# Normalising moved to ScalarE in the scan and in both expert layers, and the dispatch's first phase in two runs of 256 slots

## The chip, the cores and the metric

The kernel runs on one core of a Trainium2 chip. That core has TensorE for matrix products (PE in the profile, with its weight loads as PEld), VectorE (DVE), ScalarE (ACT), GpSimd (POOL) and SyncE (SP), which issues most transfers. The metric is the device time of one execution in microseconds (us); lower is better.

## The reference

The input x holds 2 sequences of 2048 tokens with 128 features. Four layers follow each other, each added to x: a state-space scan, a soft mixture of experts, a linear attention, and the same mixture of experts again. What matters here of the mixture of experts, for one sequence `b`:

```
x  = layernorm(x);  se = layernorm(slot_embeds) * scale      # 1024 slots (16 experts x 64)
logits[n, s] = x[n] . se[s]
dispatch = softmax of logits over the 2048 tokens n, for each slot
combine  = softmax of logits over the 1024 slots s, for each token
slots[s] = sum over n of dispatch[n, s] * x[n]
out[n]   = sum over s of combine[n, s] * expert(slots[s])
```

The slot embeddings are weights, so their normalised form is made once, while the scan runs.

## The kernel before

The program is one chain of stages: `front` and `ssm_scan` (the scan), `moe` ("moe1"), `linear_attention`, and `moe` ("moe2"). Every engine has its own instruction stream, written out in the order in which it runs; semaphores join the streams. A stage begins when the one before it has ended.

**The scan.** `ssm_scan` works through 16 tiles of 128 tokens, both sequences at once. Each engine runs a list of pieces for every tile, handed to `periods`; a piece made with `once(tile, work)` runs in one tile alone. VectorE multiplies the turned tokens (`weighted_x`, L1803), adds the residual (`residual`, L1812), makes the taps of the convolution (`taps`, L1826) and goes on from there. ScalarE applies the state's part (`state_part`, L1646, eight small instructions) and then waits for the taps before `x_tanh` (L1653). In the tiles 1 and 2 VectorE also normalises the slot embeddings, four blocks of 128 slots in each (`slots_normalise`, L1902), and in tile 3 it makes a small matrix and two columns (`fold_matrix`, L1909 to L1913), all between `weighted_x` and `residual`.

**The start of a mixture of experts.** 32 tiles of 128 tokens are normalised in 8 groups of 4 tiles (`Tokens`). Groups 0 and 1 are done by VectorE (L188), 2 and 3 by ScalarE (L195) and 4 to 7, the second sequence, by GpSimd (L202), which also splits every group into a high and a low 16-bit half (`split_on_gpsimd`, L209 and L210). TensorE transposes a group (L216), ScalarE copies its high half (`high`, L221) and VectorE subtracts the low half (`low`, L225).

**The dispatch.** It has four phases, one for each pair of a sequence and a half of the slots (512), and each phase has 16 steps, one for each tile of tokens. Step `n` makes logits of 128 tokens by 512 slots in three matmuls (L746 to L748, three steps ahead), ScalarE takes two exponentials of them, VectorE (or, in each third step, GpSimd) subtracts the high half of the exponentials from the whole (`low(n)`, L915 or L1043), and TensorE adds tokens times exponentials into the slots in three matmuls (`collect(n)`: L801, L802 and, after `low(n)`, L804). Transposes of the second sequence's groups stand in the steps 0, 2, 5 and 8 (`group_step`).

The exponent needs each slot's greatest logit first. A phase therefore needs 16 maxima: a matmul of 128 slots by 512 tokens (`max_logit`, L758) and its reduction on VectorE (`peak`, L897), with two banks between them, so that a matmul waits until the last but one reduction before it is done. After the sixteenth, VectorE joins the four chunks (L901), TensorE turns them into a row (`turn`, L785) and ScalarE writes the row beside the slots (`row`, L974). For phase 0 all 16 stand ahead of the first logits, with idle matmuls between (`keep_busy`, L780); those of later phases stand in the steps of the phase before, by `max_unit`.

## Time and profile before

| | us |
|---|---|
| median of 3 runs (905.29 to 906.51) | 906.06 |
| the profiled execution | 905.69 |
| its span, from the first instruction to the last | 904.0 |
| TensorE busy | 833.1 (92%) |
| VectorE busy | 654.8 (72%) |
| ScalarE busy | 606.0 (67%) |
| GpSimd busy | 446.9 (49%) |

The execution is 1.7 us longer than its span, which the records do not explain further. The engines take turns in setting the pace, so a share over the whole span says little about one stage: the scan's tiles stand at 36.6 to 231 us, moe1's start at 231 to 256 with its dispatch behind it, and moe2's start at 638 to 663.

### The profile page before, as it was taken

The numbers are of one execution on the slowest core, as the hardware profiler recorded it, in microseconds if no ns is written. First come the engines' busy times: TensorE is split into PE (matmuls) and PEld (weight loads), VectorE is DVE, ScalarE is ACT, GpSimd is POOL, SyncE is SP. The second block draws the span as 40 slices with busy tenths as digits, with TensorE's granted clock in tenths as the row PEclk, the third lists the DMA queues.
The fourth block names the chain that finished last, engine by engine and source line by source line (L and its number), as shares of the span: only waits on it lengthen the run. The fifth ranks groups of instructions, "written<-read, shape, count | busy, mean of one in ns | idle before, by whom it ended". The sixth has DMA issues, their size and how long they took to land. (4 is left out here: it accounts for less than half of the span.)

```text
span 904.0 us, 18096 instructions
## 1 busy us (share of the span) xinstructions
PE 833.1 (92%) x5945; PEld 542.9 (60%) x5945; DVE 654.8 (72%) x1557; ACT 606.0 (67%) x1328; POOL 446.9 (49%) x375
## 2 busy tenths in 40 slices
PE   6688899999789999989999999998789999989998
PEld 6567777777444444756666666665344444756665
DVE  5677877777666665678885599999766665678774
ACT  3675677776457767888887555543357767888887
POOL 3265788887762212322222589988662212322222
PEclk8797999999999999999999999999899999999999
DMA  6100111110000000000000000000000000000001
GB/s 154 36 18 18 36 35 35 50 37 18 1 1 1 1 1 0 2 1 2 2 1 1 1 2 0 0 0 1 0 1 1 1 1 1 2 2 25 24 19 31
DMA packets 22239, 12.78 MB, mean 14 GB/s; under 512 B 3300, under 2 KB 22168, under 8 KB 22168
## 3 DMA queue, kind: packets, MB, share of 16 engines
q1 hardware_dynamic: 17608, 10.28, 4.1%
q10 hardware_dynamic: 4560, 1.58, 0.8%
q8 instruction: 41, 0.67, 0.3%
q14 instruction: 30, 0.25, 0.1%
HBM read 9.76 MB, written 2.10 MB: 13 GB/s over the span
## 5 line engine op out<-in xcount | busy, mean ns | idle before, releaser
L630 POOL TENSOR_TENSOR moe_el<-moe_e,moe_eh 128x512 f16<-128x512 f32 x42 | 48.6, 1156 | 158.4 <-ACT moe_e L614 158.4
L1043 POOL TENSOR_TENSOR moe_el<-moe_e,moe_eh 128x512 f16<-128x512 f32 x42 | 48.5, 1155 | 154.6 <-ACT moe_e L988 154.6
L897 DVE TENSOR_REDUCE moe_mx<-moe_M 128x1 f32<-128x512 f32 x128 | 82.8, 684 | 35.3 <-PE moe_M L758 35.3
L611 ACT ACTIVATE moe_eh<-moe_L,sc 128x512 f16<-128x512 f32 x128 | 87.9, 687 | 26.9 <-PE moe_L L491 25.8
L985 ACT ACTIVATE moe_eh<-moe_L 128x512 f16<-128x512 f32 x128 | 76.3, 596 | 33.6 <-PE moe_L L748 33.6
L558 DVE TENSOR_REDUCE moe_comb_mx<-moe_M 128x1 f32<-128x512 f32 x112 | 75.5, 682 | 13.9 <-PE moe_M L466 13.9
L915 DVE TENSOR_TENSOR moe_el<-moe_L,moe_eh 128x512 f16<-128x512 f32 x86 | 58.2, 682 | 30.8 <-ACT moe_L L991 30.8
L2057 PE MATMUL att_CUM<-att_kv,upto 128*128 128x360 f32 (+1 forms) x192 | 78.3, 503 | 1.8 <-POOL att_kv L2143 0.7
L546 DVE TENSOR_TENSOR moe_el<-moe_L,moe_eh 128x512 f16<-128x512 f32 x86 | 59.0, 686 | 28.5 <-ACT moe_L L618 28.3
L2143 POOL TENSOR_TENSOR att_kv<-att_qk,att_vx 128x1152 f32<-128x1152 f32 x32 | 69.5, 2173 | 19.4 <-DVE att_qk L2170 17.3
L618 ACT ACTIVATE moe_L<-moe_L,sc 128x512 f32<-128x512 f32 x86 | 56.9, 662 | 2.8
L1725 POOL TENSOR_TENSOR ssm_pr<-ssm_dd,ssm_gm 128x1024 f32<-128x1024 f32 x16 | 37.8, 2365 | 34.9 <-DVE ssm_gm L1851 34.9
L804 PE MATMUL moe_A<-moe_el,moe_xh 128*128 128x512 f16 x128 | 48.6, 380 | 5.2 <-DVE moe_el L915 3.7
L513 PE MATMUL moe_A<-moe_eo,moe_eh 128*128 128x129 f16 x320 | 53.3, 220 | 0.0
L515 PE MATMUL moe_A<-moe_eo,moe_eh 128*128 128x128 f16 x320 | 53.3, 218 | 0.0
L991 ACT ACTIVATE moe_L<-moe_L 128x512 f32<-128x512 f32 x86 | 50.1, 582 | 2.7
L746 PE MATMUL moe_L<-seD,moe_xT 128*128 128x512 f16 x128 | 48.5, 379 | 1.8 <-DVE moe_xT L225 1.8
L2180 DVE TENSOR_TENSOR att_w<-att_CUM,att_qk 128x360 f32<-128x360 f32 (+1 forms) x96 | 47.3, 546 | 2.4 <-issue 1.7
L801 PE MATMUL moe_A<-moe_eh,moe_xh 128*128 128x512 f16 x128 | 48.6, 379 | 0.0
L489 PE MATMUL moe_L<-moe_xT,seD 128*128 128x512 f16 x128 | 48.5, 379 | 0.0
L491 PE MATMUL moe_L<-moe_xT,seD 128*128 128x512 f16 x128 | 48.5, 379 | 0.0
L748 PE MATMUL moe_L<-seD,moe_xT 128*128 128x512 f16 x128 | 48.5, 379 | 0.0
(373 smaller groups left out, 2590.3 us busy)
## 6 DMA issues: line engine op xcount, KB each, us to landing
ssm_ew<-in_Wg SPq DMA_DIRECT2D x16, 128.0 KB, 2.1
ssm_ew<-in_Wu SPq DMA_DIRECT2D x16, 128.0 KB, 2.2
ssm_ew<-in_Wd SPq DMA_DIRECT2D x16, 128.0 KB, 2.2
out<-x_res SPq DMA_DIRECT2D x16, 128.0 KB, 1.8
x_res<-in_x_dram ACTq DMA_DIRECT2D x4, 256.0 KB, 6.6
x_res<-in_x_dram SPq DMA_DIRECT2D x4, 256.0 KB, 5.9
se_nat<-in_slot_embeds ACTq DMA_DIRECT2D x1, 512.0 KB, 11.7
front_wp_nat<-in_in_proj_w SPq DMA_DIRECT2D x1, 384.0 KB, 9.4
```

The source lines that it names most:

```text
L513: nc.tensor.matmul(out, self.eh[:, r, tok], eo[:, b, k, DM:2 * DM + 1], start=(k == 0 and q == 0), stop=False, skip_group_check=True)
L515: nc.tensor.matmul(out[:, 0:P], self.eh[:, r, tok], eo[:, b, k, 0:DM], start=False, stop=False, skip_group_check=True)
L546: self.nc.vector.tensor_tensor(self.el[:, n % self.RING, :], self.LB[n % self.BANKS][:, :], self.eh[:, n % self.RING, :], ALU.subtract).th ...
L558: nc.vector.tensor_reduce(self.mx[:, s, h:h + 1], self.MB[i % 2][:, :], AX.X, ALU.max).then_inc(self.maxed, 1)
L611: nc.scalar.activation(self.eh[:, r, :], bank[:, :], ACT.Exp, bias=c.sc[:, k:k + 1]).then_inc(self.exp_hi, 1)
L618: nc.scalar.activation(bank[:, :], bank[:, :], ACT.Exp, bias=c.sc[:, k:k + 1]).then_inc(self.exp_done, 1)
L897: last = nc.vector.tensor_reduce(mx[:, j, c4:c4 + 1], MB[i % 2][:, :], AX.X, ALU.max).then_inc(maxed, 1)
L915: nc.vector.tensor_tensor(el[:, n % RING, :], LB[n % BANKS][:, :], eh[:, n % RING, :], ALU.subtract)\
L985: nc.scalar.activation(eh[:, n % RING, :], LB[n % BANKS][:, :], ACT.Exp).then_inc(exp_hi, 1)
L991: nc.scalar.activation(LB[n % BANKS][:, :], LB[n % BANKS][:, :], ACT.Exp).then_inc(exp_done, 1)
L2057: nc.tensor.matmul(CUM[n][:, 0:hi - lo], c.upto[:, :], kv[:, b, lo:hi], start=True, stop=True)\
L2143: nc.gpsimd.tensor_tensor(kv[:, b, :].rearrange("p (h e d) -> p h e d", h=AH, e=AE), k, v, ALU.mult)\
```

## The change

Three things change. In the scan, `slots_normalise` and `fold_matrix` become ScalarE's pieces, behind `state_part` and ahead of `x_tanh`; VectorE gets one small instruction, which multiplies the means by the negative scales in tile 0 and signals `se_rows`. In the mixture of experts, ScalarE normalises the groups 4 to 6 behind its four first copies and group 7 in step 6, and GpSimd normalises nothing. And phase 0 is cut in two runs of 256 slots, eight steps each: a step of it takes two token tiles, with matmuls of 256 columns. Only the eight maxima of the first run stand ahead of the first logits; the other eight stand in the steps 0 to 3, two in each, their turn in step 4 and their row in step 5. The maxima of phase 1, which stood in the steps 1 to 11, now stand in the steps 5 to 11.

```diff
     def wait_normalised(self, eng, g):
         if g < 2:
             eng.wait_ge(self.by_dve, g + 1)
-        elif g < self.HALF:
+        else:
             eng.wait_ge(self.by_act, g - 1)
-        else:
-            eng.wait_ge(self.by_pool, g - self.HALF + 1)
...
         def max_unit(p, k):
 
-            return k * 11 // OPS + (1 if p == 1 else 0)
+            return CHUNKS + 1 + k * 7 // OPS if p == 1 else k * 11 // OPS
 
         def max_ops(n):
 
             p, u = n // TILES + 1, n % TILES
-            return [(p, k) for k in range(OPS) if p < NP and max_unit(p, k) == u]
+            second = [(0, OPS // QUARTERS + 2 * n + k) for k in range(2)] if n < CHUNKS else []
+            return second + [(p, k) for k in range(OPS) if p < NP and max_unit(p, k) == u]
...
+        def parts(n):
+
+            p, t = n // TILES, n % TILES
+            if p:
+                h = PHASES[p][1]
+                return [(t, slice(0, 512), slice(h * 512, (h + 1) * 512), slice(0, 512))]
+            quarter = n // SPLIT
+            cols = slice(quarter * WIDTH, (quarter + 1) * WIDTH)
+            return [(PAIR * (n % SPLIT) + i, slice(i * WIDTH, (i + 1) * WIDTH), cols, cols) for i in range(PAIR)]
...
                 if n < BANKS:
-                    pe.wait_ge(tokens.xT_ready, tokens.HALF)
+                    pe.wait_ge(tokens.xT_ready, n + 1)
...
-            for k in range(OPS):
+            for k in range(OPS // QUARTERS):
                 max_logit(0, k)
                 keep_busy(2)
             turn(0)
...
+                if n == CHUNKS:
+                    turn(0, 1)
                 for p, k in max_ops(n):
                     max_logit(p, k)
...
             for g in range(tokens.HALF):
                 tokens.high(act, g, LB[g])
+            for g in range(tokens.HALF, tokens.NG - 1):
+                tokens.normalise_on_scalar(g)
             row(0)
...
+                if n == CHUNKS + 1:
+                    row(0, 1)
+                if n == CHUNKS + 2:
+                    tokens.normalise_on_scalar(tokens.NG - 1)
...
-            pool.wait_ge(tokens.rows.scales_ready, 1)
             for g in range(tokens.HALF):
-                tokens.normalise_on_gpsimd(tokens.HALF + g)
                 tokens.split_on_gpsimd(pool, g)
...
+            def slots_normalise(blocks):
+
+                def work():
+                    act.wait_ge(se_rows, 1)
+                    for j in blocks:
+                        last = nc.scalar.activation(se_nat[:, j, :], se_nat[:, j, :], ACT.Identity,
+                                                    scale=se_scale[:, j:j + 1], bias=se_mean[:, j:j + 1])
+                    last.then_inc(se_scaled, 1)
+                return work
...
-            periods(act, ((x_copy, 1), (first_tap, 1), (bc_copy, 1), (z_tanh, 1), (state_part, 0), (x_tanh, 1),
+            periods(act, ((x_copy, 1), (first_tap, 1), (bc_copy, 1), (z_tanh, 1), (state_part, 0),
+                          (once(1, slots_normalise(first)), 0), (once(2, slots_normalise(second)), 0),
+                          (once(3, fold_matrix), 0), (x_tanh, 1),
...
-            periods(dve, ((weighted_x, 0), (once(1, slots_normalise(first)), 0), (once(2, slots_normalise(second)), 0),
-                          (once(3, fold_matrix), 0), (residual, -1), (taps, 1), (z_gate, 1), (x_gate, 1),
+            periods(dve, ((weighted_x, 0), (residual, -1), (taps, 1), (z_gate, 1), (x_gate, 1),
```

The first place in the instruction order is ScalarE in tile 1 of the scan: `ssm_yo` is written by `state_part`, `ssm_th` by `x_tanh`, `ssm_dd` holds the decays. Before, and then in the change:

```order
L1646 ACTIVATE ssm_yo<-ssm_GB,ssm_ecum 128x64 x8
L1653 ACTIVATE ssm_th<-ssm_XB 128x512
L1661 ACTIVATE ssm_dd<-ssm_DB 128x512 x2
L1668 COPY ssm_bt<-ssm_CB 128x256
L1674 CAST ewh<-ssm_ew 128x768
```

```order
L1688 ACTIVATE ssm_yo<-ssm_GB,ssm_ecum 128x64 x8
L1751 ACTIVATE se_nat<-se_nat,ssm_se_mean,ssm_se_scale 128x128 x4
L1695 ACTIVATE ssm_th<-ssm_XB 128x512
L1703 ACTIVATE ssm_dd<-ssm_DB 128x512 x2
L1710 COPY ssm_bt<-ssm_CB 128x256
```

Four instructions that normalise slots now stand between the state's part and the tanh of the taps.

The second place is ScalarE at the start of a mixture of experts: `moe_tok_xn` is the normalised tokens, `moe_xT` the transposed high halves, `seD` the row beside the slots, `moe_eh` the first exponential. Before, and then in the change:

```order
L195 ACTIVATE moe_tok_xn<-x_res,moe_tok_shift,s 128x127 x8
L221 CAST moe_xT<-moe_L 128x512 x4
L974 ACTIVATE seD<-moe_M 1x512
L985 ACTIVATE moe_eh<-moe_L 128x512
L991 ACTIVATE moe_L<-moe_L 128x512
```

```order
L193 ACTIVATE moe_tok_xn<-x_res,moe_tok_shift,s 128x127 x8
L212 CAST moe_xT<-moe_L 128x512 x4
L193 ACTIVATE moe_tok_xn<-x_res,moe_tok_shift,s 128x127 x12
L1012 ACTIVATE seD<-moe_M 1x256
L1023 ACTIVATE moe_eh<-moe_L 128x512
```

Twelve normalising instructions now stand ahead of the row, and the row has half its columns.

The third place is TensorE in step 5 of the dispatch: `moe_L` are logits, `moe_A` takes the transposes and the slots' sums, `moe_M` the logits for maxima. Before, and then in the change:

```order
L746 MATMUL moe_L<-seD,moe_xT 128x512
L747 MATMUL moe_L<-selD,moe_xT 128x512
L748 MATMUL moe_L<-seD,moe_xT 128x512
L216 MATMUL moe_A<-ident,moe_tok_xn 128x128 x4
L758 MATMUL moe_M<-moe_xT,seZ 128x512 x2
L801 MATMUL moe_A<-moe_eh,moe_xh 128x512
L802 MATMUL moe_A<-moe_eh,moe_xh 128x512
L804 MATMUL moe_A<-moe_el,moe_xh 128x512
```

```order
L770 MATMUL moe_L<-seD,moe_xT 128x256
L771 MATMUL moe_L<-selD,moe_xT 128x256
L772 MATMUL moe_L<-seD,moe_xT 128x256
L207 MATMUL moe_A<-ident,moe_tok_xn 128x128 x4
L784 MATMUL moe_M<-moe_xT,seZ 128x512 x3
L830 MATMUL moe_A<-moe_eh,moe_xh 128x256
L831 MATMUL moe_A<-moe_eh,moe_xh 128x256
L830 MATMUL moe_A<-moe_eh,moe_xh 128x256
L831 MATMUL moe_A<-moe_eh,moe_xh 128x256
L834 MATMUL moe_A<-moe_el,moe_xh 128x256 x2
```

The step (of which three more half-width logits stand ahead of these rows) now has three maxima beside a transpose where it had two; step 8 has the same three, and the steps 6, 7 and 9 to 11 have two.

## Rows read from the trace of the kernel before

**Rows 1.** Stretches: length, busy us of PE, PEld, DVE, ACT, POOL, clock, DMA.

```profile
73.30:89.60 16.30, 13.23 (x71) 10.80 (x70) 13.22 (x22) 7.84 (x21) 9.15 (x7) 0.79 0.09 26
...
101.68:112.12 10.44, 9.99 (x71) 8.07 (x70) 7.67 (x17) 7.87 (x22) 9.07 (x7) 1.00 0.15 40
...
250.70:255.90 5.20, 3.62 (x18) 1.76 (x18) 1.33 (x3) 3.10 (x6) 5.03 (x8) 1.00 0.00 0
```

**Rows 2.** DVE in the scan by time: start, us, line, operation, [idle before, releaser].

```profile
104.92 0.42 DVE L1812 TENSOR_TENSOR x_res<-ssm_YB,x_res 128x256 f32 x1 [1.79 <-PE ssm_YB L1597]
...
198.82 0.42 DVE L1812 TENSOR_TENSOR x_res<-ssm_YB,x_res 128x256 f32 x1 [1.80 <-PE ssm_YB L1597]
```

**Rows 3.** PE in the scan by time: the transposes of tiles 1 and 4.

```profile
59.82 0.60 PE L1549 MATMUL ssm_TB<-ident,ssm_xg 128*128 128x128 f32 x4
...
101.68 0.60 PE L1549 MATMUL ssm_TB<-ident,ssm_xg 128*128 128x128 f32 x4
```

**Rows 4.** DVE groups by line and form: count, busy us, mean ns, idle before.

```profile
L1902 DVE TENSOR_SCALAR se_nat<-se_nat,ssm_se_mean,ssm_se_scale 128x128 f32<-128x128 f32 x8 | 9.8, 1278 | 0.0
...
L188 DVE TENSOR_SCALAR moe_tok_xn<-x_res,mean,s 128x127 f32<-128x127 f32 x16 | 4.3, 340 | 0.0
```

**Rows 5.** ACT by time: one tile of the scan, then moe1's start.

```profile
104.56 1.75 ACT L1646 ACTIVATE ssm_yo<-ssm_GB,ssm_ecum 128x64 f32<-128x64 f32 x8
108.00 0.60 ACT L1653 ACTIVATE ssm_th<-ssm_XB 128x512 f32<-128x512 f32 x1 [1.69 <-DVE ssm_XB L1826]
...
234.04 3.17 ACT L195 ACTIVATE moe_tok_xn<-x_res,moe_tok_shift,s 128x127 f32<-128x127 f32 x8
237.11 2.00 ACT L221 CAST moe_xT<-moe_L 128x512 f16<-128x512 f32 x4
249.31 0.59 ACT L974 ACTIVATE seD<-moe_M 1x512 f16<-1x512 f32 x1 [10.20 <-PE moe_M L785]
```

**Rows 6.** DVE at moe1's start by time.

```profile
238.17 9.82 DVE L897 TENSOR_REDUCE moe_mx<-moe_M 128x1 f32<-128x512 f32 x16 [2.20 <-PE moe_M L758]
...
248.11 2.47 DVE L225 TENSOR_TENSOR moe_xT<-moe_L,moe_xT 128x512 f16<-128x512 f32 x4
...
255.18 1.28 DVE L915 TENSOR_TENSOR moe_el<-moe_L,moe_eh 128x512 f16<-128x512 f32 x2
```

**Rows 7.** PE at moe1's start by time.

```profile
248.25 1.03 PE L785 MATMUL moe_M<-ident,moe_nmx 128*1 128x128 f32 x8 [0.79 <-DVE moe_nmx L901]
...
250.73 0.38 PE L746 MATMUL moe_L<-seD,moe_xT 128*128 128x512 f16 x1 [0.91 <-DVE moe_xT L225]
...
255.91 0.39 PE L804 MATMUL moe_A<-moe_el,moe_xh 128*128 128x512 f16 x1 [1.57 <-DVE moe_el L915]
```

**Rows 8.** PE by time: the last matmuls of the dispatch steps 11, 14 and 15.

```profile
277.29 0.38 PE L804 MATMUL moe_A<-moe_el,moe_xh 128*128 128x512 f16 x1
...
282.37 0.38 PE L804 MATMUL moe_A<-moe_el,moe_xh 128*128 128x512 f16 x1
...
283.67 0.38 PE L804 MATMUL moe_A<-moe_el,moe_xh 128*128 128x512 f16 x1
```

**Rows 9.** PE and DVE by time: the dispatch steps 5 and 6.

```profile
264.38 0.60 PE L216 MATMUL moe_A<-ident,moe_tok_xn 128*128 128x128 f32 x4
265.68 0.38 PE L804 MATMUL moe_A<-moe_el,moe_xh 128*128 128x512 f16 x1
266.24 1.28 DVE L897 TENSOR_REDUCE moe_mx<-moe_M 128x1 f32<-128x512 f32 x2
267.07 0.38 PE L758 MATMUL moe_M<-moe_xT,seZ 128*128 128x512 f16 x1 [0.36 <-DVE moe_mx L897]
```

**Rows 10.** PE in the scan by time: two matmuls of 256 columns.

```profile
109.62 0.27 PE L72 MATMUL ssm_ZB<-ssm_xT,wph 128*128 x1
109.73 0.27 PE L73 MATMUL ssm_ZB<-ssm_xT,wph 128*128 x1
```

**Rows 11.** DVE at moe2's start by time.

```profile
644.91 9.82 DVE L897 TENSOR_REDUCE moe_mx<-moe_M 128x1 f32<-128x512 f32 x16 [2.20 <-PE moe_M L758]
```

More of the change, by code:

```diff
@@ L165, in __init__ @@
         self.shift = ctx.enter_context(nc.sbuf_tensor(f"{name}_shift", [P, NT], F32))
-        self.shift_ready, self.zero, self.by_dve, self.by_act, self.by_pool = (
-            nc.alloc_semaphore(f"{name}_{what}") for what in ("shift_ready", "zero", "xn_by_dve", "xn_by_act", "xn_by_pool"))
+        self.shift_ready, self.zero, self.by_dve, self.by_act = (
+            nc.alloc_semaphore(f"{name}_{what}") for what in ("shift_ready", "zero", "xn_by_dve", "xn_by_act"))
         self.xh_hi, self.xh_ready, self.transposed, self.xT_hi, self.xT_ready = (
@@ L197, in normalise_on_scalar @@
         last.then_inc(self.by_act, 1)
-    def normalise_on_gpsimd(self, g):
-        for n in range(self.G):
-            t = g * self.G + n
-            last = self.nc.gpsimd.tensor_scalar(self.xn[:, g, n, 1:DM], self.xf[:, t, 1:DM], self.c.mean[:, t:t + 1],
-                                                self.c.s[:, t:t + 1], ALU.subtract, ALU.mult)
-        last.then_inc(self.by_pool, 1)
     def split_on_gpsimd(self, pool, g):
@@ L780, in keep_busy, with turn @@
                     nc.tensor.matmul(AG[1][:, 0:2 * P], c.seh[:, 0:P], c.seh[:, 0:2 * P], start=True, stop=True)
-            def turn(p):
-                pe.wait_ge(peak_ready, p + 1)
-                for j in range(CHUNKS):
+            def turn(p, quarter=0):
+                pe.wait_ge(peak_ready, row_number(p, quarter))
+                for j in slot_blocks(p, quarter):
                     last = nc.tensor.matmul(MB[0][0:1, j * P:(j + 1) * P], nmx[:, j:j + 1], c.ident[:, :],
@@ L799, in collect @@
                 pe.wait_ge(exp_hi, n + 1)
-                tile = b * TILES + t
-                nc.tensor.matmul(out[:, :], xh[:, tile, 0, :], eh[:, r, :], start=(t == 0), stop=False)
-                nc.tensor.matmul(out[:, :], xh[:, tile, 1, :], eh[:, r, :], start=False, stop=False)
+                begin, end = (n % SPLIT == 0, n % SPLIT == SPLIT - 1) if p == 0 else (t == 0, t == TILES - 1)
+                pieces = parts(n)
+                for i, (token, cols, sl, into) in enumerate(pieces):
+                    if token % tokens.G == 0 and h == 0:
+                        pe.wait_ge(tokens.xh_ready, b * tokens.HALF + token // tokens.G + 1)
+                    tile = b * TILES + token
+                    nc.tensor.matmul(out[:, into], xh[:, tile, 0, :], eh[:, r, cols], start=begin and i == 0, stop=False)
+                    nc.tensor.matmul(out[:, into], xh[:, tile, 1, :], eh[:, r, cols], start=False, stop=False)
                 wait_low(pe, n)
-                nc.tensor.matmul(out[:, :], xh[:, tile, 0, :], el[:, r, :], start=False, stop=(t == TILES - 1))\
-                    .then_inc(summed, 1)
+                for i, (token, cols, sl, into) in enumerate(pieces):
+                    last = nc.tensor.matmul(out[:, into], xh[:, b * TILES + token, 0, :], el[:, r, cols], start=False,
+                                            stop=end and i == len(pieces) - 1)
+                last.then_inc(summed, 1)
             def total(p):
@@ L864, in banks_free @@
                 if j == 0:
-                    pe.wait_ge(row_ready, NP + 1)
+                    pe.wait_ge(row_ready, ROWS + 1)
                 if j < 2:
@@ L938, in _ @@
                 tokens.normalise_on_vector(g)
-            for k in range(OPS):
+            for k in range(OPS // QUARTERS):
                 peak(0, k)
@@ L1896, in slots_inverse @@
                                                  [(se_scale[:, :], 0)], se_step, 4), 8)
[L1898 to L1913 removed]
+                nc.vector.scalar_tensor_tensor(out=se_mean[:, :], in0=se_mean[:, :], scalar=-1.0, in1=se_scale[:, :],
+                                               op0=ALU.mult, op1=ALU.mult).then_inc(se_rows, 1)
             def slots_low():
```

92 lines of the change are left out of this document (53 added, 39 removed).

## The prediction

> **What bounds the kernel now.** I read the table of stretches first, then the instructions in order of time of the scan and of moe1's start; the chain that ended last reaches back through moe2 alone, so the scan is judged by its periods. In a regular tile of the scan TensorE is busy 9.99 of 10.44 us at a granted clock of 1.00; at tile 2 it is busy 13.23 of 16.30 us and its mean clock is 0.79 of full speed, that is, part of the stretch at 1.2 GHz and the rest at 2.4, while VectorE has 13.22 us of work [rows 1]. The residuals of ten regular tiles start at 104.92 to 198.82, nine periods of 10.43 us [rows 2]. From the transposes of tile 1 to those of tile 4 three periods take 41.86 us [rows 3], which is 41.86 - 31.30 = 10.56 us too much. The reader is to see VectorE's normalising there: 1278 ns for one, where an almost equal instruction with 127 instead of 128 elements takes 340 [rows 4]. VectorE's queue passes in order, so the residual and the taps come late by it, and so does everything that waits for them.
>
> At the start of a mixture of experts VectorE is the bound: 16 reductions in a row, 0.614 us each, then four subtractions, and only then the first logits, while ScalarE waits 10.20 us [rows 5 to 7]. In the dispatch TensorE is the bound once the maxima are done: its steps 14 and 15 end 1.30 us apart, six matmuls of 0.215 us [rows 8].
>
> **The slots' normalising.** VectorE loses eight slow instructions in tiles 1 and 2 and four more in tile 3. Its one new instruction has 8 columns a partition and stands in tile 0 beside waits; I cost it at nothing, and at 0.2 us without that cover. ScalarE gets four instructions in each of tiles 1 and 2. Its own normalising in moe1 took 3.17 us for eight, 0.40 each, so four take 1.6 us, and between the state's part and the tanh it idles 1.69 us in a regular tile [rows 5]. The cover is only just large enough, and what passes it is paid one for one, since the tanh is waited for by VectorE. Tile 3's four are no longer than 0.40 each, with two waits for each other, and fit too. I allow 0.1 us in two tiles: the scan gains 10.4 us. The bounds are 10.56, with nothing exposed, and about 0.3, if the instructions cost on ScalarE what they cost on VectorE (5.1 us, of which 3.4 is exposed in each of three tiles). I take the first end, because the nearest row is the same operation on the same engine.
>
> The Trainium skill, "ScalarE: Activation LUTs", section "Rules for kernel authors", says that plain additions and multiplications belong on VectorE and not on ScalarE. By VectorE's shorter row (340 ns) the move gains nothing that ScalarE's 0.40 us does not cost, and the sum would be near 903; by the row of the place itself (1278 ns) it is the sum below. The Trainium skill, "SBUF — State Buffer", section "Who interferes with whom", would explain the gap between those rows: some VectorE instructions share a port with GpSimd and wait for its whole instruction, and ScalarE waits for nobody.
>
> **Ahead of the first logits.** Eight reductions less: the last ends at 238.17 + 8 x 0.614 = 243.08 instead of 247.99 [rows 6]. The turn starts 0.26 us behind it as before, at 243.34, and with two blocks instead of four ends after 0.6 us, at 243.94 (before, 249.28 [rows 7]). The row has 256 columns for 512 (0.59 us [rows 5]); I take 0.37, between half and the whole, so it ends at 244.35. Before, the first logits waited for the fourth subtraction, at 250.58 [rows 6]; now they need the first alone, which ends at 243.9. They start at 244.48 instead of 250.73: 6.25 us earlier.
>
> ScalarE must have done twelve normalising instructions before that row: from 239.1, where its four copies end [rows 5], 12 x 0.40 us lead to 243.9, and the row is wanted at 243.98. It has 0.1 us left; what passes it is paid one for one. GpSimd's splits start earlier, which nobody waits for. From the first logits to the first step's last matmul 5.18 us pass [rows 7] through transposes, ScalarE's copy and VectorE's two subtractions; two maxima more are hidden in TensorE's wait of 1.57 us there. So step 0 ends 6.25 us earlier.
>
> **Inside the steps.** Before, steps 1 to 11 take 277.29 - 255.91 = 21.38 us [rows 7, 8]. Now they hold 22 maxima instead of 16: six of the moved ones, and phase 1's in seven steps.
> - Steps 1 to 4: VectorE has 12 reductions and subtractions of 0.614 us, the joining of the chunks, and a wait of about 1.1 us for the copy of group 5, which TensorE transposes in step 2: 8.8 us.
> - Steps 5 and 8 have a transpose and three maxima. The third maximum needs the bank of the first, so its reduction must be done; that stands in VectorE's queue behind the subtraction, which waits for ScalarE's copy of the transposes. The length of that way is in the rows: in step 5 before, the transposes end at 264.98, and the next matmul that waited for the first reduction started at 267.07, 2.09 us later [rows 9]; there it was a matmul of step 6. Now it is the third of the same step, and three matmuls of 0.215 us later the step's last one starts. From the last matmul before to the transposes' end are 4 x 0.215 + 0.60 = 1.46 us. Together 1.46 + 2.09 + 0.64 = 4.19 us, twice.
> - Steps 6, 7, 9, 10 and 11: eight matmuls of 0.215 us, 1.72 each, 8.6 in all; VectorE's two reductions and one subtraction, 1.84, fit since each third step has GpSimd subtract.
>
> The sum is 8.8 + 8.4 + 8.6 = 25.8, 4.4 us more than before. Step 12, with its turn, comes 0.15 later, because the last reductions are now nearer to it; the rest is as before. Half-width matmuls are twice as many: with different weights they follow each other after 0.11 us [rows 10], 0.22 for two against 0.215. Over 16 steps that is 96 x 0.005, at most 0.5 us; I take 0.3. So each mixture of experts gains 6.25 - 4.4 - 0.15 - 0.3 = 1.4 us. moe2 opens in the same way, 16 reductions in 9.82 us [rows 11]: 2.8 us for both.
>
> The bounds for one: if no stall is left, only the eight moved matmuls count inside (1.72) with the half-width cost of 0.3, a gain of 4.2 us. If every moved reduction is paid again in full (4.9) and the third maxima stall on top (2 x 1.9, with 0.3), a loss of 2.8. I take 1.4, since the steps' own rows give it, and it lies between.
>
> **The sum.** 10.4 + 2.8 = 13.2 us. The profiled execution took 905.69, so 892.5; it lay 0.37 below the median, which gives 906.06 - 13.2 = 892.9. I predict 893.0.
>
> **Rivals.** Nothing under 0.2% (1.8 us) can be told from no change here.
> - *The eight maxima vanish in the dispatch.* TensorE and VectorE both have gaps there, and the two third maxima might find their bank free. Against it stand the two-bank rule and the 2.09 us of step 5. Both stages gain 4.2: 906.06 - 10.4 - 8.4 = 887.3.
> - *The steps give all of it back.* VectorE is late everywhere up to step 12, each stall feeding the next. For it speaks that VectorE would be busy nearly without a break from step 1 on. With MoE parts between 0 and -2.8 each: 895.7 to 901.3.
> - *ScalarE pays the same for normalising as VectorE did.* Then the scan gains next to nothing: 906.06 - 0.3 - 2.8 = 903.0. ScalarE's row of 0.40 us speaks against it. This is about what the Trainium skill's rule for authors, above, would make of the change; the rule on ports from the Trainium skill's "SBUF — State Buffer" stands against it.
> - *Slower: weight loads are no longer hidden behind half-width matmuls.* Each MoE has 192 of them instead of 96 wide ones. If a load (0.1 us) stood ahead of each, 19 us were added in each stage, and some 5 of them filled the stalls: 906.06 - 13.2 + 28 = 921. It turns into a loss overall from about 0.06 us extra a matmul. The rows of the scan, 0.11 us apart with other weights each time, speak against it.
> - TensorE's clock could fall in the two crowded stalls, of some 2 us each. In the start of moe1 it worked 3.62 of 5.20 us and kept 1.00 [rows 1]; I count it to the second rival.
>
> **How the numbers follow.** The forecast, 891 to 895.5, has 0.64; the first rival 0.12; the second 0.15; ScalarE's price 0.05; the weight loads 0.02; what I don't see, 0.02. The range of 888.5 to 897.5 holds the forecast and about half of the first two rivals, 0.78. All but the last two cases are faster by over 0.2%: 0.95 faster, 0.02 no change, 0.03 slower.
>
> **What would show it.** In the scan: the three periods from tile 1 to 4 at 10.4 to 10.5 us, ScalarE's four slots' instructions at 0.4 apart, and the tanh's wait near zero; if its wait has gone and the period is longer, the cover was too small. At moe1: the first logits 13.4 us behind the stage's first instruction (231.1), not 19.6; ScalarE free before its row. In the dispatch: step lengths of about 4.2 us at 5 and 8, with TensorE waiting for a reduction, and 1.7 between; half-width matmuls 0.11 us apart. The prediction is wrong if ScalarE's instructions stretch beside GpSimd, if the crowded steps cost nothing or twice as much, or if a wait appears at step 5 for the second run's row.

## The result and the profile after

The changed kernel takes 898.17 us (median of 4 runs, 896.69 to 898.61), the kernel before 906.01 beside it (4 runs, 905.29 to 906.51): ratio 0.9908, with an interval of 0.9893 to 0.9923. It is faster by 7.8 us, where 13.1 were forecast, and it lies 0.7 us above the range. The profiled executions differ by about as much, 7.5 us: spans of 896.5 and 904.0 us.

**The scan** did what was forecast, and a little more. From the transposes of tile 1 to those of tile 4, the forecast's own measure [rows 3], TensorE's rows in the changed kernel give 90.67 - 59.72 = 30.95 us for 41.86:

```profile
59.72 0.60 PE L1591 MATMUL ssm_TB<-ident,ssm_xg 128*128 128x128 f32 x4
...
90.67 0.60 PE L1591 MATMUL ssm_TB<-ident,ssm_xg 128*128 128x128 f32 x4
```

That is 10.91 us less, where 10.4 were forecast. These are VectorE's residuals (start, us, line, operation, idle time before and what ended it), to be read against [rows 2]:

```profile
62.84 0.42 DVE L1875 TENSOR_TENSOR x_res<-ssm_YB,x_res 128x256 f32<-128x256 f32 x1 [1.79 <-PE ssm_YB L1639]
73.14 0.42 DVE L1875 TENSOR_TENSOR x_res<-ssm_YB,x_res 128x256 f32<-128x256 f32 x1 [1.74 <-PE ssm_YB L1639]
83.44 0.42 DVE L1875 TENSOR_TENSOR x_res<-ssm_YB,x_res 128x256 f32<-128x256 f32 x1 [1.73 <-PE ssm_YB L1639]
93.87 0.42 DVE L1875 TENSOR_TENSOR x_res<-ssm_YB,x_res 128x256 f32 x1 [1.75 <-PE ssm_YB L1639]
...
209.01 0.42 DVE L1875 TENSOR_TENSOR x_res<-ssm_YB,x_res 128x256 f32<-128x256 f32 x1 [2.73 <-PE ssm_YB L1639]
218.78 0.42 DVE L1875 TENSOR_TENSOR x_res<-ssm_YB,x_res 128x256 f32<-128x256 f32 x1 [3.95 <-PE ssm_YB L1639]
```

The three periods from tile 0's residual on are 10.30, 10.30 and 10.43 us; before, the same residuals stood 14.60, 14.58 and 10.43 us apart, and tile 0's itself came 2.4 us later behind tile 1's transposes. The residual now waits for TensorE in every tile, as it did in regular tiles alone. On ScalarE the four normalisings end where the tanh begins, and the tanh waits for nothing any more:

```profile
64.17 1.69 ACT L1751 ACTIVATE se_nat<-se_nat,ssm_se_mean,ssm_se_scale 128x128 f32<-128x128 f32 x4
65.91 0.60 ACT L1695 ACTIVATE ssm_th<-ssm_XB 128x512 f32<-128x512 f32 x1
```

The last interval between residuals, 209.01 to 218.78, is 9.77 us, where it was 8.10.

**The stretches** of the changed kernel (length, busy us of PE, PEld, DVE, ACT and POOL, granted clock, DMA share and GB/s), the answer to [rows 1]: tile 2, the scan's end, and moe1's maxima.

```profile
73.14:83.44 10.30, 9.90 (x69) 8.11 (x68) 7.74 (x18) 9.36 (x26) 9.06 (x7) 1.00 0.13 40
...
215.00:221.70 6.70, 5.25 (x22) 3.19 (x21) 0.91 (x3) 1.10 (x4) 2.38 (x2) 0.75 0.01 1
228.00:232.50 4.50, 4.50 (x23) 3.12 (x24) 1.81 (x3) 3.95 (x10) 4.26 (x6) 0.62 0.00 0
```

In tile 2 the clock is back at 1.00, and VectorE has 7.74 us of work instead of 13.22. Two stretches have a low clock that they did not have before: the scan's end, 0.75, and moe1's maxima, 0.62. From the first logits to the first step's end 5.22 us pass, at a clock of 1.00 (5.18 before).

**moe1's start**, whose first instruction stands at 221.7 us, answers to [rows 5 to 7]. (The starts of the stages are taken to 0.1 us here and below, so what is counted from them is good to 0.1 us.) VectorE by time, its eight normalisings as a group and then the sixth and the seventh of them alone:

```profile
224.47 3.40 DVE L186 TENSOR_SCALAR moe_tok_xn<-x_res,mean,s 128x127 f32<-128x127 f32 x8
...
225.75 0.63 DVE L186 TENSOR_SCALAR moe_tok_xn<-x_res,mean,s 128x127 f32<-128x127 f32 x1
226.31 1.31 DVE L186 TENSOR_SCALAR moe_tok_xn<-x_res,mean,s 128x127 f32<-128x127 f32 x1
```

GpSimd's first split in the same time:

```profile
225.65 0.65 POOL L200 CAST moe_xh<-moe_tok_xn 128x512 f16<-128x512 f32 x1 [3.52 <-DVE moe_tok_xn L186]
226.38 1.15 POOL L201 TENSOR_TENSOR moe_xh<-moe_tok_xn,moe_xh 128x512 f16<-128x512 f32 x1
```

In the kernel before, GpSimd was not idle at that place either: it normalised its first group there. VectorE's eight, GpSimd's four, and TensorE's transposes of the kernel before:

```profile
233.82 2.15 DVE L188 TENSOR_SCALAR moe_tok_xn<-x_res,mean,s 128x127 f32<-128x127 f32 x8
233.78 3.67 POOL L202 TENSOR_SCALAR moe_tok_xn<-x_res,mean,s 128x127 f32<-128x127 f32 x4 [2.29 <-DVE s L104]
235.07 0.63 PE L216 MATMUL moe_L<-ident,moe_tok_xn 128*128 128x128 f32 x4 [2.03 <-DVE moe_tok_xn L188]
236.03 1.89 PE L216 MATMUL moe_L<-ident,moe_tok_xn 128*128 128x128 f32 x12 [0.33 <-DVE moe_tok_xn L188]
```

There VectorE's eight took 2.15 us, and it was GpSimd's four that took longer, 3.67 us for the 3.22 of its later groups. ScalarE's twelve normalisings in the changed kernel, and the row behind them:

```profile
230.43 4.72 ACT L193 ACTIVATE moe_tok_xn<-x_res,moe_tok_shift,s 128x127 f32<-128x127 f32 x12
236.77 0.37 ACT L1012 ACTIVATE seD<-moe_M 1x256 f16<-1x256 f32 x1 [1.63 <-PE moe_M L811]
```

And TensorE, from the transposes to the first logits:

```profile
225.73 0.63 PE L207 MATMUL moe_L<-ident,moe_tok_xn 128*128 128x128 f32 x4 [2.04 <-DVE moe_tok_xn L186]
227.93 1.98 PE L207 MATMUL moe_L<-ident,moe_tok_xn 128*128 128x128 f32 x12 [1.57 <-DVE moe_tok_xn L186]
229.70 0.63 PE L784 MATMUL moe_M<-moe_xT,seZ 128*128 128x512 f16 x1
...
233.53 0.38 PE L784 MATMUL moe_M<-moe_xT,seZ 128*128 128x512 f16 x1
...
237.29 0.27 PE L770 MATMUL moe_L<-seD,moe_xT 128*128 128x256 f16 x1
237.40 0.27 PE L771 MATMUL moe_L<-selD,moe_xT 128*128 128x256 f16 x1
```

The first logits stand 237.29 - 221.7 = 15.59 us behind the stage's first instruction, not the 13.4 of the forecast (19.63 before); in moe2 14.40. VectorE's eight normalisings take 3.40 us for 2.15: two of them stretch, to 0.63 and 1.31 us from 0.34, and each ends within 0.1 us of the end of one of GpSimd's rows. TensorE waits for them twice, 2.04 us as before and then 1.57 for 0.33, and its maxima then take 0.63 us where they later take 0.38. ScalarE's twelve take 4.72 us and are done at 235.15, ahead of the turn, as worked out. The half-width matmuls follow each other after 0.11 us.

**Inside the steps.** The last matmuls of steps 4 and 5 and TensorE's maxima between them, the answer to [rows 8, 9]:

```profile
251.48 0.38 PE L834 MATMUL moe_A<-moe_el,moe_xh 128*128 128x256 f16 x2
...
252.79 0.59 PE L784 MATMUL moe_M<-moe_xT,seZ 128*128 128x512 f16 x2
...
255.04 0.38 PE L784 MATMUL moe_M<-moe_xT,seZ 128*128 128x512 f16 x1 [1.66 <-DVE moe_mx L930]
...
255.69 0.38 PE L834 MATMUL moe_A<-moe_el,moe_xh 128*128 128x256 f16 x2
```

VectorE in the same time:

```profile
253.61 0.69 DVE L216 TENSOR_TENSOR moe_xT<-moe_A,moe_xT 128x512 f16<-128x512 f32 x1 [2.54 <-ACT moe_xT L212]
254.22 1.93 DVE L930 TENSOR_REDUCE moe_mx<-moe_M 128x1 f32<-128x512 f32 x3
```

Step 5 takes 255.69 - 251.48 = 4.21 us (4.19 forecast), and its third maximum waits 1.66 us for the first one's reduction, which stands behind the subtraction. Steps 1 to 15 take 1.93, 2.18, 2.63, 2.23, 4.21, 1.74, 1.74, 4.21, 1.74, 1.74, 1.74, 2.51, 1.43, 1.30 and 1.30 us, together 32.64 for 27.76 before. Steps 6, 7 and 9 to 11 were forecast at 1.72 each.

### The profile page after: what moved, and what is told of

Same layout as the page of the kernel before. It is cut to its first block and busy times, and to the rows that moved or that the text cites. A ratio compares the mean times of both kernels' runs of the same rounds, so it can differ in the third digit from the quotient of the medians.

```text
span 896.5 us, 18518 instructions
## 1 busy us (share of the span) xinstructions
PE 828.4 (92%) x6105; PEld 560.5 (63%) x6105; DVE 645.7 (72%) x1548; ACT 623.5 (70%) x1374; POOL 420.3 (47%) x343
## 5 line engine op out<-in xcount | busy, mean ns | idle before, releaser
L770 PE MATMUL moe_L<-seD,moe_xT 128*128 128x512 f16 (+1 forms) x160 | 53.8, 336 | 0.0
L772 PE MATMUL moe_L<-seD,moe_xT 128*128 128x512 f16 (+1 forms) x160 | 53.8, 336 | 0.0
L771 PE MATMUL moe_L<-selD,moe_xT 128*128 128x512 f16 (+1 forms) x160 | 53.8, 336 | 0.0
L830 PE MATMUL moe_A<-moe_eh,moe_xh 128*128 128x512 f16 (+1 forms) x160 | 52.2, 337 | 0.0
L831 PE MATMUL moe_A<-moe_eh,moe_xh 128*128 128x512 f16 (+1 forms) x160 | 52.1, 336 | 0.0
L834 PE MATMUL moe_A<-moe_el,moe_xh 128*128 128x512 f16 (+1 forms) x160 | 48.7, 337 | 3.6 <-DVE moe_el L951 2.3
L784 PE MATMUL moe_M<-moe_xT,seZ 128*128 128x512 f16 x128 | 43.0, 385 | 8.3 <-DVE moe_mx L930 8.0
```

Of the source, the lines that this page charges most:

```text
L770: nc.tensor.matmul(bank[:, cols], xT[:, 0, tok], c.seD[:, b, sl], start=True, stop=False)
L771: nc.tensor.matmul(bank[:, cols], xT[:, 0, tok], c.selD[:, sl], start=False, stop=False)
L772: last = nc.tensor.matmul(bank[:, cols], xT[:, 1, tok], c.seD[:, b, sl], start=False, stop=True)
L830: nc.tensor.matmul(out[:, into], xh[:, tile, 0, :], eh[:, r, cols], start=begin and i == 0, stop=False)
```

## The experiments

A time stands with its range and its ratio to the kernel before, which ran on the same chip: 905.36 us (900.73 to 908.16) beside e1 to e4, 905.02 (901.06 to 906.88) beside e5 to e8, and 904.65 (900.96 to 907.86) beside e9 to e12. With such a spread, medians of different groups that lie 1 or 2 us apart are not told apart; the parts of a stage are read from the traces, of which each run has one. "Step 15" is the start of the last matmul of the dispatch's step 15, counted from the stage's start (52.57 us before, 53.45 after in moe1; 52.61 and 52.26 in moe2).

**e1_scan_only: the kernel before with the scan's part of the change alone** (the `slots_normalise` and `fold_matrix` on ScalarE, dispatch untouched).

> Only the slots' normalising and the fold matrix go to ScalarE; the mixtures of experts are as before. First theory (the scan's part holds, and the missing time is lost elsewhere): the three periods of tiles 1 to 4 fall to 10.3 to 10.5 us each and the scan's body is 11.0 us shorter, so the time is 895.0 us if TensorE's clock stays full at the scan's end, 896.7 if it falls there to half as in the changed kernel (1.7 us). Rival (the scan's edit itself brings the half clock, by the order it leaves behind): 896.7 in every run, and TensorE's last output product 1.9 us instead of 1.05.

896.57 us (895.96 to 897.87), ratio 0.9910 (0.9883 to 0.9938). The periods of tiles 1 and 2 are 10.3 us, step 15 stays at 52.57 in both stages. The scan's part alone is as fast as the whole change.

**e2_moe_only: the kernel before with the dispatch's part alone.**

> The scan is as before; the mixtures of experts are the changed ones. First theory (the start of each stage loses what GpSimd's early splits take from VectorE, and the steps lose 4.9 us): VectorE's eight normalising instructions take 3.4 us as in the changed kernel, the first logits stand 14.4 to 15.6 us behind the stage's start (19.6 before), and step 15 at 52.2 to 53.5 us (52.6 before): 905 to 907 us in all. Rival (the slow start is made by the half clock that comes over from the shortened scan): normalising 2.15 us, first logits at 13.4 us, about 903.2 us.

906.53 us (901.41 to 909.04), ratio 1.0009 (0.9987 to 1.0032): no gain. The steps are those of the whole change to 0.01 us, the first logits stand 15.58 us (moe1) and 16.65 us (moe2) behind the start. moe2's start as a stretch:

```profile
638.90:650.90 12.00, 10.46 (x43) 7.14 (x44) 7.62 (x23) 10.64 (x23) 7.68 (x12) 0.50 0.01 2
```

TensorE is granted 0.50, 1.2 GHz, in the whole of it.

**e3_pool_hold: GpSimd's splits wait until VectorE has normalised both of its groups.**

```diff
+            pool.wait_ge(tokens.by_dve, 2)
             for g in range(tokens.HALF):
                 tokens.split_on_gpsimd(pool, g)
```

> The changed kernel, but GpSimd waits until VectorE has normalised both of its groups before it splits the first. First theory (GpSimd's splits hold up VectorE's normalising): the eight instructions fall from 3.4 to 2.15 us, the first logits come 0.9 us earlier in moe2 (13.5 us behind the stage's start) and 0.9 to 2.2 us earlier in moe1, and the time falls from 898.2 to 895.5 to 896.5 us. Rival (VectorE's normalising is slow for a reason of its own, such as the scaling columns or the clock): 3.4 us stay and the time is 898 us.

894.43 us (892.83 to 895.73), ratio 0.9884 (0.9856 to 0.9913). VectorE's normalisings as a group (count, then the shortest, middle and longest in ns), the changed kernel and then this one:

```profile
L186 DVE TENSOR_SCALAR moe_tok_xn<-x_res,mean,s x16: 332/341/1318, 224.5 to 636.5; 128x127 f32<-128x127 f32 x16
```

```profile
L186 DVE TENSOR_SCALAR moe_tok_xn<-x_res,mean,s x16: 334/339/343, 223.5 to 633.3; 128x127 f32<-128x127 f32 x16
```

In the changed kernel the longest takes 1318 ns, and the eight of a stage 3.40 us; with GpSimd held back none is above 343, and the eight take 2.12 us. The first logits come 0.92 us earlier in moe1 (14.67) and 0.91 in moe2 (13.49, close to the 13.4 of the forecast); the steps are unchanged. The two starts give 1.8 us of the gain over the changed kernel; the low clock at the scan's end, worth 1.67 us in the changed kernel's first trace, is not in this run's trace either. moe1 still loses a microsecond, and its stretches show where:

```profile
220.70:224.70 4.00, 1.91 (x16) 1.51 (x17) 3.40 (x17) 3.93 (x7) 0.33 (x2) 1.00 0.00 0
224.70:230.70 6.00, 5.59 (x28) 4.05 (x28) 2.66 (x7) 5.77 (x15) 4.81 (x6) 0.72 0.01 3
```

TensorE has 1.91 us of work ahead of the transposes, waits 2.04 us, and is then granted 0.72 on the mean.

**e4_peaks_first: in the steps with a transpose, VectorE reduces the maxima before it subtracts the transposes' high half.**

```diff
+                crowded = any(n == group_step(c4) for c4 in range(1, CHUNKS))
+                if crowded:
+                    for p, k in max_ops(n):
+                        peak(p, k)
...
-                for p, k in max_ops(n):
-                    peak(p, k)
+                if not crowded:
+                    for p, k in max_ops(n):
+                        peak(p, k)
```

> The changed kernel, but in steps 2, 5 and 8 VectorE reduces the step's maxima before it subtracts for the transposed group. First theory (in steps 5 and 8 the third maximum waits for a reduction that stands behind the subtraction, which waits for ScalarE's copy): the two steps fall from 4.2 to about 3.1 us, and the steps 0 to 15 by 2 to 3 us in each mixture of experts, so about 893.7 us. Rival (VectorE's sheer amount of work sets these steps, whatever its order): the steps 1 to 11 keep their sum, and the time stays at 898 us.

895.11 us (894.49 to 895.55), ratio 0.9895 (0.9868 to 0.9922). VectorE in step 5, and the third maximum on TensorE:

```profile
251.31 1.94 DVE L930 TENSOR_REDUCE moe_mx<-moe_M 128x1 f32<-128x512 f32 x3 [2.14 <-PE moe_M L784]
253.17 0.68 DVE L216 TENSOR_TENSOR moe_xT<-moe_A,moe_xT 128x512 f16<-128x512 f32 x1
```

```profile
252.15 0.38 PE L784 MATMUL moe_M<-moe_xT,seZ 128*128 128x512 f16 x1 [0.66 <-DVE moe_mx L930]
```

The third maximum waits 0.66 us instead of 1.66, and steps 5 and 8 fall from 4.21 to 3.21 us. Part comes back in steps 4, 6, 7 and 10; steps 1 to 15 take 31.15 us, 1.5 less, not the 2 to 3 expected. So the way named in the forecast, a reduction behind a subtraction behind ScalarE's copy, is the stall of these steps.

**e5_hold_warm: e3, with 32 idle matmuls ahead of the transposes instead of 16** (`keep_busy(32)`).

> GpSimd's splits wait for the two normalised groups (as in e3_pool_hold), and the idle matmuls ahead of the transposes are doubled, 32 for 16. If TensorE's pause before the transposes is what lets its clock fall, the first logits come about 13.5 us behind the stage's first instruction in both MoEs (14.7 and 13.5 in e3_pool_hold), and the kernel takes about 893.2 us. If the clock falls whatever stands ahead of the transposes, the first MoE stays at 14.7 us and the time at 894.4; if the idle matmuls delay the transposes, the first logits come later than that.

894.40 us (893.05 to 895.80), ratio 0.9896 (0.9869 to 0.9923): no better than e3. In moe1 the first logits stand at 13.58 us, and the clock stays up:

```profile
221.10:225.10 4.00, 3.65 (x32) 3.06 (x32) 3.38 (x17) 3.91 (x7) 0.34 (x2) 1.00 0.02 4
225.10:231.10 6.00, 5.21 (x32) 3.02 (x33) 3.78 (x9) 6.00 (x16) 4.78 (x6) 1.00 0.00 0
```

In moe2 they stand at 13.94, 0.45 later than in e3. There the stage is entered at the low clock, and the idle matmuls take 5.43 us; the transposes start behind them, 5.3 us behind the stage's start instead of 3.95. So the first theory held in moe1, and in moe2 the last one, that the idle matmuls delay the transposes.

**e12_warm_only: the changed kernel with 32 idle matmuls, GpSimd's splits not held.**

> The changed kernel with 32 idle matmuls for 16 ahead of the transposes, and GpSimd's splits where the change put them. If the two losses at the start add up (1.2 to 1.3 us from GpSimd beside VectorE's normalising, 1.1 to 1.2 us from TensorE's low clock in moe1), the first logits come about 14.5 us behind the start in moe1, with the granted clock at 1.00 from the transposes on, and VectorE's eight normalisings still take 3.4 us. If the low clock follows from VectorE's lateness, it falls again and 15.6 us stay.

896.58 us in its one run. VectorE's eight take 3.40 us, and 15.9 us stay in moe1 (moe2 14.42). The idle matmuls reach nearly up to the first transposes (a wait of 0.29 us is left), but the second wait, 1.57 us, is still there, and the clock falls behind it:

```profile
219.60:223.60 4.00, 3.70 (x33) 3.10 (x34) 3.46 (x18) 3.95 (x7) 0.43 (x3) 1.00 0.02 4
223.60:229.60 6.00, 4.43 (x22) 3.40 (x22) 2.79 (x5) 4.93 (x12) 5.36 (x7) 0.72 0.00 0
```

So the two losses of moe1's start don't simply add up: with VectorE late, more idle matmuls save nothing here.

**e9_after_again: the changed kernel, unaltered, for a second trace.**

> The changed kernel once more, unaltered, for a second trace. In its first trace the scan's last residual interval took 9.77 us (8.10 before the change) with TensorE's granted clock at 0.50, and one VectorE instruction of the attention stage waited 1.2 us in all for nothing that the profile shows. If the change itself brings the low clock at the scan's end, 9.8 us come again; if it falls there in some executions only, 8.10 us can come, and the span is then about 894.9 us instead of 896.5. The attention stage's 0.65 us come again if they belong to the program, and not if they belong to an execution.

897.85 us (897.15 to 899.29), ratio 0.9926 (0.9903 to 0.9949). The scan's end and moe1's start as stretches:

```profile
213.70:220.40 6.70, 5.18 (x38) 3.73 (x36) 2.18 (x8) 1.15 (x5) 3.47 (x4) 1.00 0.00 1
223.40:230.40 7.00, 4.65 (x20) 3.58 (x21) 3.66 (x9) 5.70 (x14) 5.49 (x7) 0.59 0.01 2
```

The scan's last interval is 8.11 us here, at a clock of 1.00, as before the change. But moe1's first logits stand at 16.34 us. The low clock at the scan's end belongs to some executions (the first trace and e1's; none of the nine other traces with the scan's code on ScalarE shows it), and that of moe1's start comes at another place in each trace. The attention stage is the same as in the first trace.

**e10_dve_pad: the changed kernel with eleven one-column memsets on VectorE in the scan's tile 0**, since the change takes twelve instructions from VectorE and adds one.

> The changed kernel with eleven one-column memsets on VectorE in the scan's tile 0, so that VectorE's queue holds as many instructions ahead of the attention stage as before the change. If the 0.65 us that the attention stage takes longer (first to last of its 32 GpSimd products 120.8 us instead of 120.2) come from where VectorE's instructions now lie in its queue, the stage goes back to 120.2 us and VectorE's wait for nothing at the stage's normalising line is gone; if they come from elsewhere, 120.8 us stay. The scan's periods stay at 10.3 us either way.

895.93 us in its one run, its span 894.2. The attention stage, untouched by the change, took 0.66 us longer after it: from the first to the last of its 32 products on GpSimd 120.83 us for 120.17. At the stage's normalising line VectorE idles 1.3 us in the changed kernel, most of it "issue", and 0.4 in this one. "Issue" is time in which the engine waited for nothing that the profile shows. The changed kernel's waits have a row for it (us in total, times, longest):

```profile
DVE att_o L2256 <- issue: 1.2, 6, 0.4
```

All six go with the memsets, and the stage takes 120.18 us again. All traces with fewer VectorE instructions in the scan have the 0.66 us; the kernel before, e2 and e8, which keep them, and this one have not.

**e8_dve_tile0: the kernel before, with VectorE normalising all eight slots' blocks in tile 0, right behind the inverse roots.**

```diff
+                slots_normalise(first)()
+                slots_normalise(second)()
...
-            periods(dve, ((weighted_x, 0), (once(1, slots_normalise(first)), 0), (once(2, slots_normalise(second)), 0),
+            periods(dve, ((weighted_x, 0),
```

> The kernel before, with VectorE doing all eight slots' normalisings in the scan's tile 0 right behind the inverse roots, where GpSimd does not yet run beside it; the fold matrix stays where it was. If GpSimd beside it is what makes one take 1.28 us, the eight take 0.27 to 0.34 us each there (2.2 to 2.7 us in all), the periods of tiles 1 and 2 fall to 10.3 to 10.4 us as after the change, tile 0 pays the 2.2 to 2.7 us, and the kernel takes 899 to 901 us. If the normalisings are as long on VectorE anywhere (1.1 to 1.3 us each, 9 to 10 us together), tile 0 pays what the others save, and the time stays at 904 to 906 us.

898.16 us (897.37 to 900.21), ratio 0.9940 (0.9919 to 0.9961). VectorE's rows, and below them GpSimd at the same time:

```profile
50.25 2.14 DVE L1904 TENSOR_SCALAR se_nat<-se_nat,ssm_se_mean,ssm_se_scale 128x128 f32<-128x128 f32 x8
...
62.88 0.42 DVE L1812 TENSOR_TENSOR x_res<-ssm_YB,x_res 128x256 f32<-128x256 f32 x1 [1.79 <-PE ssm_YB L1597]
73.19 0.42 DVE L1812 TENSOR_TENSOR x_res<-ssm_YB,x_res 128x256 f32<-128x256 f32 x1 [1.75 <-PE ssm_YB L1597]
...
85.06 0.43 DVE L1812 TENSOR_TENSOR x_res<-ssm_YB,x_res 128x256 f32<-128x256 f32 x1
```

```profile
46.86 2.35 POOL L1725 TENSOR_TENSOR ssm_pr<-ssm_dd,ssm_gm 128x1024 f32<-128x1024 f32 x1 [1.92 <-DVE ssm_gm L1851]
53.07 1.06 POOL L1734 TENSOR_TENSOR ssm_xw<-ssm_xt,ssm_dd 128x512 f32<-128x512 f32 x1 [3.85 <-DVE ssm_xt L1803]
```

Where GpSimd idles (49.2 to 53.1) one of the eight takes 344 ns on the mean, one following the other after 0.27 us, against 1278 ns for one in [rows 4]. Tile 0's residual starts at 62.88, as in the changed kernel. The next period is 10.31; the one that holds the fold matrix, which stayed on VectorE, is 11.87, 1.57 too long.

**e6_hold_peaks: e3 and e4 together.**

> Both edits of e3_pool_hold and e4_peaks_first together. If the two losses are separate (VectorE beside GpSimd at the start, the order of low halves and maxima inside the steps), the starts are those of e3_pool_hold (13.5 to 14.7 us) and steps 1 to 15 those of e4_peaks_first (31.2 us): step 15 begins 49.9 to 51.0 us behind the stage's start, and the kernel takes about 891.4 us. If both edits save the same wait, step 15 stays near 51.3 to 52.3 us and the time at 893.5 or more.

891.24 us (890.51 to 891.81), ratio 0.9862 (0.9836 to 0.9887). The first logits stand at 14.50 and 13.48 us, steps 1 to 15 take 31.16, step 15 comes at 50.88 and 49.86. The two losses are separate.

**e7_even: e6 with the maxima spread more evenly** (two of the second run's ahead of step 0, its row a step earlier, phase 1's two to a step from step 4 on).

```diff
-            return CHUNKS + 1 + k * 7 // OPS if p == 1 else k * 11 // OPS
+            return CHUNKS + k // 2 if p == 1 else k * 11 // OPS
...
-            second = [(0, OPS // QUARTERS + 2 * n + k) for k in range(2)] if n < CHUNKS else []
+            second = [(0, OPS // QUARTERS + 2 * (n + 1) + k) for k in range(2)] if n < CHUNKS - 1 else []
```

> As e6_hold_peaks, with the second run's eight maxima two ahead of step 0 and two in each of steps 0 to 2, its row a step earlier, and the next phase's sixteen maxima two to a step in steps 4 to 11. If the 4.2 us steps are only a crowd of maxima and second-batch evictions in one step, no step of 1 to 11 is above 2.5 us, steps 1 to 15 take 28 to 29 us, step 15 begins 48 to 49 us behind the stage's start and the kernel takes 888 to 890 us. If VectorE's whole work in the steps is what binds, the sum stays that of e6_hold_peaks and so does the time.

889.34 us (888.83 to 891.25), ratio 0.9847 (0.9821 to 0.9873). Step 15 comes at 49.23 and 49.31 us. The steps' sum is 30.08, not the 28 to 29 expected: step 6 takes 3.33, behind ScalarE's last normalised group:

```profile
249.09 1.65 ACT L193 ACTIVATE moe_tok_xn<-x_res,moe_tok_shift,s 128x127 f32<-128x127 f32 x4
250.64 0.58 ACT L1033 ACTIVATE moe_eh<-moe_L 128x512 f16<-128x512 f32 x1
```

**e11_even_spread: e7 with that group spread over steps 4 to 7, and 32 idle matmuls.**

```diff
-                if n == CHUNKS + 2:
-                    tokens.normalise_on_scalar(tokens.NG - 1)
+                if CHUNKS <= n < CHUNKS + tokens.G:
+                    tokens.normalise_on_scalar(tokens.NG - 1, (n - CHUNKS,))
```

> As e7_even, with 32 idle matmuls at the start as in e5_hold_warm, and ScalarE's last normalised group spread over steps 4 to 7, one tile a step, instead of all four in step 6. In e7_even step 6 takes 3.33 us with ScalarE's four instructions (1.65 us) ahead of its exponential. If those are what makes it long, step 6 falls to about 2.0 us, steps 4, 5 and 7 grow by 0 to 0.4 us each, step 15 begins 48.0 to 48.7 us behind the stage's start, and the kernel takes 887.5 to 888.7 us. If VectorE binds there, the sum of steps 1 to 15 stays at 30.1 us and the time at 889.3.

888.77 us (887.49 to 889.45), ratio 0.9820 (0.9795 to 0.9845): the fastest here, though by no more than the runs of e7 spread. Step 6 falls to 2.19 us, step 4 grows by 0.31, steps 1 to 15 take 29.26 us, and step 15 comes at 48.40 and 48.75.

## Why the prediction missed, by its own steps

The account, from the two traces of the changed kernel against that of before (us; a minus is a gain; e9 is the second). "The scan" holds its opening too, which differs from trace to trace: in the traces with the scan's code on ScalarE this part gained 9.9 to 11.6, the stretch from tile 1's transposes to tile 4's 10.9 in each:

| part | forecast | first trace | second trace |
|---|---|---|---|
| scan, to the last residual but one | -10.4 | -11.05 | -10.77 |
| its last interval, and on to moe1 | 0 | +1.65 | +0.07 |
| moe1, to the first logits | -6.25 | -4.04 | -3.29 |
| moe1, steps 0 to 15 | +4.85 | +4.92 | +4.92 |
| from there to moe2 | 0 | +1.42 | +1.47 |
| moe2, to the first logits | -6.25 | -5.27 | -5.28 |
| moe2, steps 0 to 15 | +4.85 | +4.92 | +4.93 |
| to the end | 0 | -0.05 | +0.15 |
| sum | -13.2 | -7.5 | -7.8 |

**Right: the scan.** ScalarE's four took 1.69 us against the 1.6 forecast and its idle time of 1.69, and nothing of it is exposed. The price of 1278 ns was indeed that of the place beside GpSimd: the same instruction takes 344 ns where GpSimd idles (e8), and in the trace of the kernel before each of the eight ends 0.08 us behind the end of one of GpSimd's instructions. The rival that ScalarE pays as VectorE did is out, and with it what the forecast made of the Trainium skill's "ScalarE: Activation LUTs", section "Rules for kernel authors". The rule against it holds: the Trainium skill's "SBUF — State Buffer", section "Who interferes with whom", has VectorE and GpSimd exclude each other for whole instructions on a shared port, and the two prices of one instruction, 0.34 and 1.28 us, agree.

**Right: inside the steps.** Steps 1 to 4 took 8.97 us for 8.8, the crowded steps 4.21 for 4.19, those between them 1.74 for 1.72; the half-width matmuls stand 0.11 apart, and step 12 is 0.15 longer. The sum, 4.92 with step 0, came out within 0.1 us of the 4.85 forecast, and e4 shows that the stall is the one named.

**Wrong: ahead of the first logits.** The step that failed is the sentence that GpSimd's splits start earlier, "which nobody waits for". Nobody waits for their result; but they now run beside VectorE's second normalised group, and two of VectorE's instructions in each stage stretch, the longest to 1318 ns for 340. This is the effect by which the scan's term was explained, met again two paragraphs on and not applied. Holding the splits back returns 0.92 and 0.91 us (e3). The rule just named, of the Trainium skill's "SBUF — State Buffer", covers this place too, and the trace agrees: an instruction of one engine stands until one of the other has ended (VectorE's seventh at 227.62 us, GpSimd's subtraction at 227.53). Before the change it does not: GpSimd's normalising began first, at 233.78, and of VectorE's eight, from 233.82 on, none took more than 0.37 us, while GpSimd's own four stretched (3.67 us for 3.22). So what GpSimd runs there counts, and not only that it runs.

The rest of the gap at moe1 is TensorE's clock. The forecast considered it only for the crowded steps, where nothing fell, and took the start's rates as the profiled execution had them, at 1.00. In the changed kernel's first trace TensorE works 1.91 us, waits 2.04, works 0.63, waits 1.57, and behind that is granted 1.2 GHz (0.50 from 228.9 to 232.2 us). In all six traces with the early splits (both of the changed kernel, e2, e4, e10 and e12) moe1's start has a stretch at 1.2 GHz, and the first logits stand at 15.58 to 16.34 us. In five of them the clock falls within a microsecond of the end of the second wait; in e9 it is at 0.50 already from 224.7 us, behind the first wait, which was there before the change too.

With the splits held the second wait is 0.3 us or less. With 16 idle matmuls the low clock then comes in two traces of three (14.67 in e3, 14.50 in e6, but 13.49 in e7), with 32 in neither of two (13.58 in e5, 13.49 in e11). With the dispatch of before it comes in one of three (20.71 in e8, 19.63 in the other two). In e3, e6, e8 and e9 it falls behind the first wait, that is in four of the eleven traces with 16 idle matmuls. So VectorE's lateness does not only cost its own 0.9 us; it also makes TensorE's second wait, and where the clock was still up by then it fell behind that wait in each of five traces, and in none of five where the second wait was short (before, e1, e5, e7, e11). In moe2 the low clock is there on entry before and after (0.50 over the first 3 us of both); where it lasts through the maxima, as in e2, the first logits come 2.25 us later than in the changed kernel's moe2, and in e4, where it falls again at the end of the second wait, 1.5 us later.

So of the 3.2 us missing at the two starts in the first trace 1.8 are GpSimd's, about 1.1 the clock's in moe1 (e3 against e5; e7, where the clock stayed up, gives 1.2), and most of the rest is the 0.1 us by which 13.49 differs from the forecast's 13.38, twice.

**Not foreseen: two places that the change does not touch.** The scan's last interval lost 1.67 us to the low clock in the first trace, and nothing in the second. Between the two stages 1.4 us were lost: 0.66 in attention, which comes and goes with the number of VectorE's instructions ahead of it (e10), and 0.7 to 0.8 behind it, where TensorE's clock falls earlier in the stage's last six us (0.51 on the mean for 0.69). In e10, with attention's time restored, that stretch is still 0.8 us longer. From the last of attention's products to moe2 it is 11.8 us in the three traces in which the clock falls latest (before, e4 and e8), 12.1 in e1 and e2, and 12.5 in the others, in which it falls first. As e4 holds the whole change, the change alone does not bring these 0.7 us. Why the clock falls in some executions at the scan's end, and why earlier behind attention, stays open.

None of the three signs that the prediction named for being wrong came: ScalarE's instructions did not stretch (0.42 us each), the crowded steps took 4.21 us, and step 5 waited for no row. The miss lay ahead of the places they watch.

The rivals: that the steps give everything back (895.7 to 901.3) comes nearest in time, but by another way. The steps gave back what was forecast; the gain at the starts was too small. That the eight maxima vanish is out by the steps' 4.92 us, and that weight loads show is out by the half-width matmuls, 0.11 us apart. Taken alone the dispatch's part gains nothing (e2), and the whole gain of the change is the scan's (e1).

## What to carry to other kernels

When a change lets GpSimd start earlier, or run something else, look at what VectorE does at that moment and not only at who reads the result: one instruction of VectorE that TensorE was waiting for took four times as long, and GpSimd's head start was worth nothing. Where an engine comes to wait twice within a few microseconds, price its slow case too, here TensorE at 1.2 GHz. Before moving slow work to another engine, see whether its price belongs to the work or to the place: the same eight instructions on VectorE, eleven and twenty-three microseconds earlier, gave most of the scan's gain (e8).

## What the runs showed of the hardware that was not expected

- Eleven tiny instructions on VectorE early in the program (0.25 us in all) took 0.66 us away from a stage more than 440 us later: six waits for nothing that the profile shows, up to 0.4 us each, came and went with VectorE's count of instructions ahead of them. What lies behind it was not tried further.
- Idle matmuls meant to hold TensorE's clock cost time where it is low on entry: 32 took 3.65 us at a clock of 1.00 and 5.43 us in moe2, where the clock was 0.50 at first, and delayed the transposes by 1.3 us (e5).
- The same code can meet the low clock in one execution and not in the next: the scan's end took 9.77 us in one trace of the changed kernel and 8.11 in the other, moe1's start 15.59 and 16.34. Even the dispatch of the kernel before, whose first logits stood at 19.63 us in moe1, had them at 20.71 in e8.
